# A graph attention kernel: head 0's row of source scores by one small product and a turn on VectorE, and ScalarE's first one-hot moved by one column

**Trace summary.** One profiled execution on the slowest core, in us unless ns is written; L12 is line 12 of the kernel. 1 busy time (PEld: TensorE's weight loads), 2 busy tenths in 40 slices (PEclk: granted clock), 3 DMA queues, 4 the chain that ended last, 5 costly groups with the idle time before them and its releaser, 6 DMA issues.

```text
span 635.0 us, 9251 instructions
## 1 busy us (share of the span) xinstructions
PE 626.7 (99%) x3353; PEld 536.9 (85%) x3362; DVE 536.8 (85%) x974; ACT 337.6 (53%) x570; POOL 210.6 (33%) x133
## 2 busy tenths in 40 slices
PE   9999999999999999999999999999999999999996
PEld 5766568989888898989899988999898989887885
DVE  8999997989989887778686958797798869898967
ACT  7899992545625645553354635363445344534282
POOL 2000000131643834076405840384208540451230
PEclk9999999999999999999999999999999999999999
DMA  8422403116153423043302520260217130500002
GB/s 321 161 71 81 148 27 100 50 51 199 34 166 122 153 98 102 1 141 109 100 0 71 179 65 11 76 224 19 81 40 233 52 100 6 218 26 0 1 2 99
DMA packets 22172, 59.34 MB, mean 93 GB/s; under 512 B 2544, under 2 KB 2800, under 8 KB 22128
## 3 DMA queue, kind: packets, MB, share of 16 engines
q1 hardware_dynamic: 21984, 58.69, 28.0%
q10 hardware_dynamic: 144, 0.07, 0.0%
HBM read 54.03 MB, written 4.72 MB: 93 GB/s over the span
## 4 chain that ended last, share of the span: by engine, by line
PE 85%; DVE 10%; issue 1%; ACT 1%; DMA 1%; POOL 1%; ACTq 0%; DVEq 0%
PE O L1390 27%; PE R L1281 8%; PE R L1287 8%; PE R L1284 8%; PE O L1298 7%; PE R L1357 6%; PE R L1363 6%; PE R L1360 6%; DVE ohd L728 1%; DVE L L885 1%; PE O L1357 1%; PE O L1363 1%; PE O L1360 1%; PE O L1539 1%; PE O L1545 1%
## 5 line engine op out<-in xcount | busy, mean ns | idle before, releaser
L1195 POOL TENSOR_TENSOR W2l<-Wr,W2h 128x768 fp32r<-128x768 f32 x48 | 91.9, 1935 | 133.3 <-ACT W2h L443 133.3
L1281 PE MATMUL R<-W1h,xTh 128*128 128x384 f32 x312 | 106.1, 340 | 0.4 <-ACT h L455 0.4
L1199 POOL TENSOR_TENSOR Pl<-L,Ph 128x512 fp32r<-128x512 f32 x34 | 55.9, 1662 | 152.4 <-ACT Ph L491 152.4
L1287 PE MATMUL R<-W1h,xTl 128*128 128x384 f32 x312 | 104.8, 336 | 0.0
L1284 PE MATMUL R<-W1l,xTh 128*128 128x384 f32 x312 | 104.8, 336 | 0.0
L1189 POOL TENSOR_TENSOR W1l<-Wr,W1h 128x768 fp32r<-128x768 f32 x30 | 59.6, 2010 | 116.9 <-ACT W1h L432 116.8
L768 DVE CUSTOM_DVE_ANT_0 junk<-h,abc 128x768 bf16<-128x768 f32 x64 | 66.9, 1046 | 23.2 <-ACT h L455 21.6
L1390 PE MATMUL O<-W2h,gh 128*128 128x256 f32 (+1 forms) x384 | 78.2, 338 | 0.0
L1390 PE MATMUL O<-W2h,gl 128*128 128x256 f32 (+1 forms) x384 | 77.8, 337 | 0.0
L1390 PE MATMUL O<-W2l,gh 128*128 128x256 f32 (+1 forms) x384 | 77.2, 335 | 0.0
L1357 PE MATMUL R<-Ph,hh 128*128 128x512 f32 x168 | 66.3, 395 | 0.0
(11 more groups left out here) (201 smaller groups left out, 1178.3 us busy)
## 6 DMA issues: line engine op xcount, KB each, us to landing
Wr<-in_W SPq DMA_DIRECT2D x101, 384.0 KB, 3.6
abc<-in_as SPq DMA_DIRECT2D x9, 384.0 KB, 4.1
abc<-in_ad SPq DMA_DIRECT2D x9, 384.0 KB, 5.3
h_rows<-h SPq DMA_DIRECT2D x8, 384.0 KB, 2.3
hl<-h_rows SPq DMA_DIRECT2D x8, 384.0 KB, 5.9
xin<-in_xT SPq DMA_DIRECT2D x6, 256.0 KB, 5.7
xr<-in_x SPq DMA_DIRECT2D x1, 1536.0 KB, 7.7
out<-res SPq DMA_DIRECT2D x4, 384.0 KB, 2.3
```

Source lines behind the costliest of these rows:

```text
L1195: e.tensor_tensor(W2l[:, m % N2, :], Wr[:, n, :], W2h[:, m % N2, :].bitcast(f32), ALU.subtract).then_inc(s_w2l, 1)
L1199: e.tensor_tensor(Pl[:, t, d0:d1], L[:, t, d0:d1], Ph[:, t, d0:d1].bitcast(f32), ALU.subtract).then_inc(s_Pl, 1)
L1281: e.matmul(bank[:, 0:HALF], xTh[:, f, xs], hi[:, ws], start=f == 0, stop=False)
L1287: m = e.matmul(bank[:, 0:HALF], xTl[:, f, xs], hi[:, ws], start=False, stop=f == FT - 1)
```

**Old kernel.**

- median of 3 runs: 636.97 us (636.82 to 637.44)
- profiled execution, time / span: 636.94 / 635.0 us
- TensorE matmul busy: 626.7 us (99%)
- VectorE busy: 536.8 us (85%)
- ScalarE busy: 337.6 us (53%)
- GpSimd busy: 210.6 us (33%)
- chain that ended last, by engine: PE 85%, DVE 10%, issue 1%, ACT 1%, DMA 1%, POOL 1%
- mean granted TensorE clock: 0.998

**Computes.**

```python
def gat_layer(x, W, a_s, a_d, b, edge_index, concat):
    h = (x @ W).reshape(n, H, C)
    src, dst = (edge_index[0], edge_index[1])
    alpha_s = jnp.einsum('nhc,hc->nh', h, a_s)
    alpha_d = jnp.einsum('nhc,hc->nh', h, a_d)
    e = jax.nn.leaky_relu(alpha_s[src] + alpha_d[dst], NEG_SLOPE)
    m = jax.ops.segment_max(e, dst, num_segments=n)
    e = jnp.exp(e - m[dst])
    denom = jax.ops.segment_sum(e, dst, num_segments=n)
    alpha = e / (denom[dst] + EPS)
    out = jax.ops.segment_sum(h[src] * alpha[:, :, None], dst, num_segments=n)
    return out.reshape(n, H * C) + b

h = jax.nn.elu(gat_layer(x, W1, a_src1, a_dst1, b1, edge_index, True))
x = _layernorm(x + gat_layer(h, W2, a_src2, a_dst2, b2, edge_index, True))
```

**Change tried.** For head 0 the four TensorE transposes are replaced by what heads 2 to 6 do: a product of the source scores with quad on VectorE (now right behind the last one-hot), one small matmul with `four` on TensorE (into bank O5, ahead of block 5 of head 1 in place of ahead of block 6), and a 32x32-block transpose on VectorE into bank O4, between the product for the destinations and the maxima. The semaphore values of the sources' path move by one, as head 0 now counts too. Apart from that, the first source one-hot that ScalarE makes is that of column 2 in place of column 1, and VectorE makes that of column 1.

```diff
     def on_act(j):
-        return j == 1 or j >= 14 and j % 16 in (1, 3, 5, 8, 10, 12, 14)
+        return j == 2 or j >= 14 and j % 16 in (1, 3, 5, 8, 10, 12, 14)
...
-        OWN = {("B", 0, 2): O[4], ("B", 0, 3): O[5], ("as", 0, 0): O[4], ("as", 1, 0): O[5], ("den", 0, 0): O[4],
+        OWN = {("xs", 0, 0): O[5], ("B", 0, 2): O[4], ("B", 0, 3): O[5], ("as", 0, 0): O[4], ("as", 1, 0): O[5], ("den", 0, 0): O[4],
...
             if kind == "xs":
-                return s_srow, h - 1
+                return s_srow, h
...
             def source_columns(h):
 
+                if h == 0:
+                    e.wait_ge(s_four, 11)
                 e.wait_ge(s_asd, 8 * h + 8)
                 e.tensor_tensor(asm[:, :, :], by_quarter(asd[:, h % 2, 0, :]), by_tile, ALU.mult).then_inc(s_asm, 1)
 
             def source_row(h):
                 cols = ring_bank("xs", h, 0)[:, 0:NT * 4]
                 e.wait_ge(s_bc, bc_value(h, 0))
-
-                e.wait_ge(*released(RING[RING_AT["as", h, 0] - 2]))
+                if h:
+
+                    e.wait_ge(*released(RING[RING_AT["as", h, 0] - 2]))
                 e.transpose(ring_bank("as", h, 0)[:, :].rearrange("p (c j) -> p c j", j=32), cols.unsqueeze(2).broadcast_to([128, NT * 4, 32])).then_inc(s_srow, 1)
...
                 e.tensor_tensor(adm[:, :, :], by_quarter(asd[:, h % 2, 1, :]), by_tile, ALU.mult).then_inc(s_adm, 1)
-                if 2 <= h < H - 1:
+                if h != 1 and h < H - 1:
                     source_row(h)
                 for t in range(lo, hi):
                     if t == 0:
-                        if 2 <= h < H - 1:
-                            e.wait_ge(s_srow, h - 1)
+                        if h != 1 and h < H - 1:
+                            e.wait_ge(s_srow, max(h, 1))
                         else:
                             e.wait_ge(s_bc, bc_value(h, 0))
...
                 one_hot(j)
+            source_columns(0)
             wait_abc(1)
             e.wait_ge(s_h32, 10)
             sums_h(1, 0, h32[:, 0, :], abc[:, 1, :, :])
...
             def sources(h, ready):
 
-                if 2 <= h < H - 1:
+                if h != 1 and h < H - 1:
                     bank = take("xs", h, 0)
-                    e.wait_ge(s_asm, h - 1)
+                    e.wait_ge(s_asm, max(h, 1))
                     e.matmul(bank[:, 0:NT * 4], four[:, :], asm[:, :, :].rearrange("p t b -> p (t b)"), start=True, stop=True).then_inc(s_bc, 1)
                     return
...
             for n in range(4, 8):
+                if n == 5:
+                    e.wait_ge(s_four, 6)
+                    sources(0, 8)
                 if n == 6:
                     e.wait_ge(s_cst, 4)
                     e.wait_ge(s_ji, 2 * len(GROUPS))
...
                         m.then_inc(s_mt, 1)
-                    sources(0, 8)
                 half_B(1, n // 2, n % 2, take("B", 1, n),
```

**Predicted.** TensorE was taken to set the time at head 0's row: 0.44 us saved less 0.22 for the small product, plus 0.0 to 0.1 at the start, so 636.97 - 0.22 - 0.05, about 636.7 us, range 636.1 to 637.4.

**After the run.** The edit hardly moved the run time (-0.14%).

| | before | after |
|---|---|---|
| median, 22 runs each | 637.20 us (636.82 to 637.50) | 636.31 us (636.15 to 636.67) |
| profiled execution, time / span | 636.94 / 635.0 us | 636.64 / 634.8 us |

The changed kernel is 0.89 us faster: ratio 0.9986, 95% interval 0.9980 to 0.9992. The two profiled executions differ by 0.30 us only; what stands behind that is told together with the main cause.

The account below looks back on a forecast made before the run.

Parts of the forecast that it names:

- the sum: Whole kernel: 636.97 - 0.22 - 0.05, about 636.7 us, the gain at head 0's row and at the start.
- TensorE sets the time at head 0's row of source scores: Head 0's row: TensorE is on the chain of waits up to 115.05 us, then ScalarE's eviction of head 1's last block.
- four transposes less save 0.44 us: Head 0's row, TensorE: taking away the four transposes removes 0.44 us of the chain.
- The small product that takes their place: Head 0's row, TensorE: one added small product costs 0.22 us, leaving 0.22 us gained.
- VectorE's turn of the row: Head 0's row, VectorE: an added turn of 0.71 us fits inside 1.30 us of idle time.
- its maxima start 0.4 us earlier: Head 0's row, VectorE: maxima can start some 0.4 us before 108.53, off the chain, giving nothing more.
- ScalarE's first one-hot, of column 2 in place of column 1: Kernel start: TensorE no longer waits for column 1's one-hot, but needs VectorE's low W1 half at 8.45; gain 0.0 to 0.1 us.
- The strongest way to the other side: VectorE's additions meet GpSimd otherwise; one more 1.67 us stretch in place of 0.70 gives 637.7 us; slower by over 0.2%: 0.05.
- the sum's silence on everything behind 130 us: After the denominators at 127.5 us: dense TensorE work carries the same 0.2 us to the end, with no other term.

**Why the prediction was right, and what it left out.**

The prediction said 636.7 us, within 0.2% of the 636.97 us that it knew, in a range of 636.1 to 637.4; 636.31 us was measured, 0.89 us or 0.14% under the 637.20 of before. So range and direction held, but most of the gain came from something that wasn't in the sum: that the time fell into the range is in part luck.

- **TensorE sets the time at head 0's row of source scores, and four transposes less save 0.44 us of it: right.** These 0.44 us are gone from the chain of waits.
- **The small product that takes their place costs 0.22 us: right.** 103.94 to 104.51 us, 0.57 us against 0.35. Net, the stretch from 101 to 112 us fell from 10.88 us to 10.68 with the new row (four traces, 10.68 to 10.70) and stayed at 10.88 or 10.89 with TensorE's old work, where 0.22 us had been forecast.
- **VectorE's turn of the row hides in its idle time: right; its maxima start 0.4 us earlier: half.** The turn took 0.72 us, and the maxima over the neighbours waited 0.61 us more, for the mask. Against ScalarE's eviction just ahead, which stood 0.49 us later than before, the first maximum stood 0.25 us later: a lead of 0.24 us. The mask's cast began at 108.05 and VectorE at 108.78, 0.73 us later; before, the cast began at 107.56, and the first maximum had been forecast for 0.57 us behind that. It cost nothing, as VectorE waits again before 115.66.
- **ScalarE's first one-hot, of column 2 in place of column 1, gives 0.0 to 0.1 us: right, at its lower end.** Alone it measured 637.40 us against 637.35. TensorE came to the first W1 products 0.31 us earlier and then waited for VectorE's low half all the same.
- **The strongest way to the other side, a new meeting of VectorE and GpSimd: didn't come.** VectorE's addition at 121 us took 1.67 us as before.
- **The step that failed is the sum's silence on everything behind 130 us.** It carried 0.2 us unchanged to the end. But the change adds two instructions to VectorE's stream, and everything behind them sits at other places of that stream.

**The main cause of the measured 0.89 us is VectorE's longer instruction stream.** With those two instructions and their waits alone, TensorE's work as before, the kernel was 0.64 us faster (636.71 against 637.35 us, ratio 0.9989, interval 0.9980 to 0.9998). The other 0.20 us is what TensorE saves at the row; 0.64 and 0.20 make 0.84, near to 0.89, and the interval of the 0.64 is wide (0.1 to 1.3 us). The traces put the first part into head 6, from ScalarE's casts of W1 at 474 us to its next one at 484.5, which waits for a load of W1. With the old stream that takes 10.26 to 10.76 us (five traces, mean 10.44), in the changed kernel with or without the one-hot's move 9.74 to 10.09 us (three traces, mean 9.86): 0.58 us. The W1 load there lands 3.8 to 4.3 us after its issue with the old stream in five traces of five, and after 3.3 to 3.6 us in six of six with any other. A load of W1 is on the chain of waits in all five traces of the old stream; where it lands after 3.3 us with the longer stream, the chain is TensorE's work alone (three traces). VectorE's 0.26 us gap between two small operations at 481 us goes too, and the load of VectorE's instructions, 8 KB over queue q14, moves from 483 us, amid the W1 load, to 479 us, ahead of its issue.

A transfer that has such an instruction load in its time lands late in three more places:

- With head 0's two products with quad made by GpSimd, the q14 load stands at 483.25 us. The first W1 load lands after 3.3 us all the same, but the second after 4.6 us, as with the old stream (4.6 to 4.9 where it wasn't held back); with the q14 load at 479 us it lands after 3.9 to 4.3 us.
- With one 128x1 memset more on VectorE, the last store, with a q14 load at 634.25 us in it, lands after 3.3 us, where the ten other traces have 2.3.
- The store issued at 628.6 us in the changed kernel, with a q14 load at 629.25 us, lands after 2.7 us, and after 2.9 to 3.1 in the three other traces with the same stream; the seven others have 2.3.

It isn't so everywhere. The load of W1 issued at 475 us has the q14 load of 479 us in its time in five of the six traces with a changed stream; it lands after 5.3 to 5.9 us with it and 5.3 to 5.8 without.

The traces don't show the whole 0.89 us. The first trace of each kernel has only 0.30 us between them: that of the changed kernel came to 101 us 0.30 us late, from TensorE's slow first blocks, and that of the kernel before had its W1 load land after 3.8 us, the shortest of its kind. On average the spans of the three traces of the change, with or without the one-hot's move, are 0.48 us shorter than the five with the old stream: the row and head 6 give more than that, and the start takes 0.27 us back. All six traces with a changed VectorE stream come to 101 us 0.16 to 0.42 us behind the first trace of before, and the other four with the old one 0.01 to 0.06. How much of that the runs without a trace have isn't known.

**What stays open.** How VectorE's place in its stream makes a load of weights land 0.5 us later isn't shown. That it is the instruction load is likely from the places above, but the first W1 load with the products on GpSimd and the load of 475 us speak against it as the only condition. The loads of W1 behind the first one don't explain it: with the second held back from 481.01 to 482.25 us, the first still landed after 3.8 us. Nor was the landing moved by itself, so that its price is read from the traces and not from an experiment of its own. Whether the late start of the six traces belongs to the longer stream or is chance isn't shown either.

On instruction loads, the Trainium skill (Runtime: NRT & Kernel Launch, "Instruction fetch mechanics") says that they come in blocks while the engine works on, and that crossing a block boundary costs one DMA tail bump, "mostly hidden". Three places here look otherwise. VectorE's gap in head 6 was 0.26 us and moved with its stream; with two products moved to GpSimd a sum on VectorE took 2.63 us in place of 0.96, with an instruction load at 483.25 us in it; and with one 128x1 memset added the time from the last store's issue to the end grew from 2.72 to 3.65 us, with an instruction load at 634.25 us behind VectorE's last work.

**What to carry to other kernels.**

When an edit adds or removes instructions on an engine, compare the whole trace with the old one by the starts of rows that both have: a step in a stretch that the edit doesn't touch is a matter of where instructions now lie, and may be larger than what was meant (0.64 against 0.20 us here). To part the two, run the edit's instruction stream without its work. A gain won so is not the design's: with one tiny instruction in place of the two the time was 637.53 us against 637.14, no gain at all, so for steps under a microsecond in a long kernel it is worth trying a few lengths at the end.

**What the runs showed of the hardware.**

- Instruction loads show in the trace. VectorE's go over q14 here, at 0.15 MB in 18 loads some 8 KB each, as they moved when only VectorE's stream did (483.0 to 479.5 us with one instruction of 128x1 more). The Trainium skill (Runtime: NRT & Kernel Launch, "Instruction fetch mechanics") tells of blocks of 16 KiB: q8's 27 loads of 0.44 MB agree with it, q14's don't, and the measured size holds here.
- Transfers of 384 KB with a q14 load in their time landed later in several places, and not in all: the W1 load of head 6 after 3.8 to 4.3 us in place of 3.3 to 3.6, the last store after 3.3 in place of 2.3.
- TensorE's first matmuls run at the lower clock, and the moment of the rise differs by microseconds. The warm-up matmuls of 512 columns took 0.43 us each (3.43 us for 8, the 1.2 GHz level), later ones 0.23 (2.75 us for 12, about the 2.4 GHz level). In the first trace of before the count blocks ran at the fast rate from their start at 4.46 us, in that of after they still took 0.43 us each up to about 7.0 us, though TensorE worked without a pause, and the first W1 products began at 8.58 in place of 7.75 us. The lag was 0.79 us up to 61 us and 0.30 us at 80 and at 101 us: in between TensorE of the kernel before waits for VectorE (0.39 us at 79.65 us), and that of the changed one doesn't. The profile's granted clock reads 1.00 in both stretches; the duration of a matmul tells the level. The Trainium skill (TensorE: Matmul & The Clock Gate, part 1) says that the moment is run-variable; the traces agree in that it differs. Four traces of the eleven had their first W1 products behind 8.5 us, all with a changed VectorE stream; whether that is chance is open.
